# Small keys' softmax sums as 32 by 32 tiles, and linear attention's transposes moved between the halves of the shifted pair scores

### Which function is being tuned?

```python
# linear attention, 16 heads of 16
q, k = relu(q), relu(k)
z   = 1.0 / (einsum('bhnd,bhd->bhn', q, k.sum(axis=2) + EPS) + EPS)
kv  = einsum('bhnd,bhnc->bhdc', k, v)
out = einsum('bhnd,bhdc->bhnc', q, kv) * z[..., None]
x   = x + out.reshape(B, N, D) @ Wout + bout
# cross attention, 16 heads of 16, 77 keys
scores = einsum('bhid,bhjd->bhij', q, k) * scale      # q from x, k and v from the context
attn   = softmax(where(context_mask, scores, max_neg))
x      = x + einsum('bhij,bhjd->bhid', attn, v).reshape(B, N, D) @ Wo
```

### What was edited?

O2 and V2 shrink from 128 columns (V2: 16 heads of 16) to two heads of 16 per 32-partition strip, masked by A4 and A2 (which of two neighbouring heads a partition belongs to) in place of HM16 and BM. The one 128 by 128 matmul per group becomes four matmuls of 32 rows by 32 columns, one for each strip j. Group g = 1 writes its outputs one column strip further on (`home`), so the eight small tiles of both groups lie in eight different places of the array, and both groups' column-tiled matmuls now come ahead of all small ones. Each group gets a bank of its own (denominators 4 and 5, weighted values 6 and 7), the rows of wo are loaded in the shifted order, and the transposes of xn2 go from bank 6 to bank 3. TensorE transposes `otok` between the shifted pair scores of g = 0 and g = 1, and ScalarE copies them ahead of all five exponentials.

```diff
@@ GpSimd
-                pool.tensor_tensor(O2[par][:], BM[:], column(VALID2, b).broadcast_to([P, P]), ALU.mult).then_inc(g_one, 1)
+                pool.tensor_tensor(O2[par][:], A2[:, :, None].broadcast_to([P, 2, HD]), column(VALID2, b)[:, :, None].broadcast_to([P, 2, HD]),
+                                   ALU.mult).then_inc(g_one, 1)
@@ VectorE
-                vec.scalar_tensor_tensor(out=V2[par][:], in0=ps[:, 2, D:2 * D].rearrange("p (h i) -> p h i", h=H),
-                                         scalar=column(VALID2, b), in1=HM16[:, :, None].broadcast_to([P, H, HD]),
+                vec.scalar_tensor_tensor(out=V2[par][:].rearrange("p g a i -> p (g a) i"), in0=ps[:, 2, D:D + 2 * 2 * HD].rearrange("p (q i) -> p q i", i=HD),
+                                         scalar=column(VALID2, b), in1=A4[:, :, None].broadcast_to([P, 4, HD]),
                                          op0=ALU.mult, op1=ALU.mult).then_inc(v_v2, 1)
...
-                vec.scalar_tensor_tensor(out=o2[:], in0=ps[:, 4, :], scalar=-1.0, in1=rden[:], op0=ALU.mult, op1=ALU.mult).then_inc(v_o2, 1)
+                vec.scalar_tensor_tensor(out=o2[:].rearrange("p (g n) -> p g n", g=2), in0=ps[:, 6:8, 0:N], scalar=-1.0,
+                                         in1=rden[:].rearrange("p (g n) -> p g n", g=2), op0=ALU.mult, op1=ALU.mult).then_inc(v_o2, 1)
@@ ScalarE
                     sc.activation(mrow[:], ps[:, 3, 0:N // 2].bitcast(BF16), ACT.Copy).then_inc(a_m, 1)
                     ge(act, p_av, b)
-                    exponentials(b, CHUNKS[0])
                 if s:
                     act.wait_ge(p_oT, b + 2)
...
                 if t_:
-                    for c in CHUNKS[1:]:
+                    for c in CHUNKS:
                         exponentials(b, c)
@@ TensorE
+            def home(j, g):
+
+                c = (j + g) % NPAIR
+                return slice(32 * c, 32 * c + 32)
+
             def denominators(b, par):
 
                 pe.wait_ge(g_one, b + 1)
+                pe.wait_ge(a_e, exps_until(b, 0))
                 for g in range(2):
-                    o = slice(g * N, (g + 1) * N)
                     for j in range(NPAIR):
-                        if g == 0:
-                            pe.wait_ge(a_e, exps_until(b, max(2, 1 + j)))
-                        te.matmul(ps[32 * j:32 * j + 32, 5, o], O1[par][:].rearrange("p a i -> p (a i)"), expT[:, 1 + j, g, :],
+                        if g == 0 and j > 1:
+                            pe.wait_ge(a_e, exps_until(b, 1 + j))
+                        te.matmul(ps[home(j, g), 4 + g, 0:N], O1[par][:].rearrange("p a i -> p (a i)"), expT[:, 1 + j, g, :],
                                   start=True, stop=False)
-                    last = te.matmul(ps[:, 5, o], O2[par][:], expT[:, 0, g, :], start=False, stop=True)
+                for g in range(2):
+                    for j in range(NPAIR):
+                        last = te.matmul(ps[home(j, g), 4 + g, 0:N], O2[par][32 * j:32 * j + 32].rearrange("p a i -> p (a i)"),
+                                         expT[32 * j:32 * j + 32, 0, g, :], start=False, stop=True)
                 last.then_inc(p_den, 1)
 
             def weighted_values(b, par):
...
-                        te.matmul(ps[32 * j:32 * j + 32, 4, o], V1[par][:, g * NPAIR + j].rearrange("p a i -> p (a i)"),
+                        te.matmul(ps[home(j, g), 6 + g, 0:N], V1[par][:, g * NPAIR + j].rearrange("p a i -> p (a i)"),
                                   expT[:, 1 + j, g, :], start=True, stop=False)
-                    last = te.matmul(ps[:, 4, o], V2[par][:, g * HG:(g + 1) * HG].rearrange("p h i -> p (h i)"), expT[:, 0, g, :],
-                                     start=False, stop=True)
+                for g in range(2):
+                    for j in range(NPAIR):
+                        last = te.matmul(ps[home(j, g), 6 + g, 0:N], V2[par][32 * j:32 * j + 32, g].rearrange("p a i -> p (a i)"),
+                                         expT[32 * j:32 * j + 32, 0, g, :], start=False, stop=True)
                 last.then_inc(p_av, 1)
...
                     pe.wait_ge(g_kbd, b + 1)
-                    shifted_pairs(b, par)
+                    shifted_pairs(b, par, 0)
                 if s:
                     pe.wait_ge(v_o, b + 2)
                     transpose_tiles(0, otok, p_oT)
                 if t_:
+                    shifted_pairs(b, par, 1).then_inc(p_sT, 1)
                     shifted_rest(b, par)
...
                     pe.wait_ge(v_xn[1], b + 2)
-                    transpose_tiles(6, xn2, p_xn[1])
+                    transpose_tiles(3, xn2, p_xn[1])
...
                     pe.wait_ge(a_xn[1], b + 2)
-                    ge(pe, v_o2, b + 1)
+                    ge(pe, v_rd, 2 * b + 2)
                     queries(4, 4, xn2T, v_xl[1], b + 2, p_q2)
```

More of the change, by code:

```diff
@@ L110, in attention_phase @@
         BM = sb("BM", [P, P], F32)
-        HM16 = sb("HM16", [P, H], F32)
+        A4 = sb("A4", [P, 4], F32)
         A2 = sb("A2", [P, 2], F32)
@@ L180, in attention_phase @@
         O1 = [sb(f"O1{i}", [P, 2, HD], F32) for i in range(2)]
-        V2 = [sb(f"V2{i}", [P, H, HD], F32) for i in range(2)]
-        O2 = [sb(f"O2{i}", [P, P], F32) for i in range(2)]
+        V2 = [sb(f"V2{i}", [P, 2, 2, HD], F32) for i in range(2)]
+        O2 = [sb(f"O2{i}", [P, 2, HD], F32) for i in range(2)]
         q2T = [sb(f"q2T{i}", [P, KC, N], F16) for i in range(2)]
@@ L422, in _ @@
             pool.tensor_copy(BM[:].rearrange("p (h i) -> p h i", h=HG), HM[:, :, None].broadcast_to([P, HG, HD]))
-            pool.tensor_copy(HM16[:].rearrange("p (g h) -> p g h", g=2), HM[:, None, :].broadcast_to([P, 2, HG]))
             pool.tensor_copy(A2[:], HM[:, 0:2]).then_inc(g_c, 1)
@@ L427, in _ @@
                 pool.tensor_tensor(A2[:], A2[:], HM[:, 2 * j:2 * j + 2], ALU.add).then_inc(g_c, 1)
+            gp.wait_ge(g_c, 10)
+            pool.tensor_copy(A4[:].rearrange("p (g a) -> p g a", g=2), A2[:, None, :].broadcast_to([P, 2, 2])).then_inc(g_c, 1)
             gp.wait_ge(a_mk, 2)
@@ L445, in score_constants @@
                                        pattern=[[-2, 2], [-1, 2], [0, JA]], channel_multiplier=1).then_inc(g_c, 1)
-                    gp.wait_ge(g_c, 11 + j)
-            gp.wait_ge(ld_w, 16 * 8)
+                    gp.wait_ge(g_c, 12 + j)
+            gp.wait_ge(ld_w, 16 * 10)
             def body(b, par, h):
@@ L633, in small_values @@
                 dve.wait_ge(p_v, b + 1)
-                vec.scalar_tensor_tensor(out=V2[par][:], in0=ps[:, 2, D:2 * D].rearrange("p (h i) -> p h i", h=H),
-                                         scalar=column(VALID2, b), in1=HM16[:, :, None].broadcast_to([P, H, HD]),
+                if only(b, 0):
+                    dve.wait_ge(g_c, 11)
+                vec.scalar_tensor_tensor(out=V2[par][:].rearrange("p g a i -> p (g a) i"), in0=ps[:, 2, D:D + 2 * 2 * HD].rearrange("p (q i) -> p q i", i=HD),
+                                         scalar=column(VALID2, b), in1=A4[:, :, None].broadcast_to([P, 4, HD]),
                                          op0=ALU.mult, op1=ALU.mult).then_inc(v_v2, 1)
@@ L655, in exact_quotient @@
                 ge(dve, a_o2T, b)
-                vec.tensor_tensor(o2[:], ps[:, 5, :], rden[:], ALU.mult).then_inc(v_rd, 1)
+                vec.tensor_tensor(o2[:].rearrange("p (g n) -> p g n", g=2), ps[:, 4:6, 0:N], rden[:].rearrange("p (g n) -> p g n", g=2),
+                                  ALU.mult).then_inc(v_rd, 1)
                 dve.wait_ge(v_rd, 2 * b + 1)
@@ L735, in body @@
                     dve.wait_ge(a_xn[1], b + 2)
-                    low(6, xn2T, NUP, v_xl[1])
+                    low(3, xn2T, NUP, v_xl[1])
                 if there(b - 1):
@@ L768, in _ @@
             sc.preload_act_table_set("natural_log_exp_and_others")
-            for n, w in enumerate((wout, wq, wo)):
+            for n, w in enumerate((wout, wq)):
                 act.dma_start(wa[:, (3 + n) * KC * D:(4 + n) * KC * D].rearrange("p (k n) -> p k n", k=KC),
                               w.rearrange("(k p) n -> p k n", p=P)).then_inc(ld_w, 16)
+            act.dma_start(wa[:, 5 * KC * D:5 * KC * D + D], wo[0:P, :]).then_inc(ld_w, 16)
+            act.dma_start(wa[32:P, 5 * KC * D + D:6 * KC * D], wo[P:2 * P - 32, :]).then_inc(ld_w, 16)
+            act.dma_start(wa[0:32, 5 * KC * D + D:6 * KC * D], wo[2 * P - 32:2 * P, :]).then_inc(ld_w, 16)
             def high_attention_weights(half):
@@ L812, in quotient @@
                 ge(act, v_o2, b)
-                sc.activation(rden[:], ps[:, 5, :], ACT.Ln).then_inc(a_ln, 1)
+                sc.activation(rden[:].rearrange("p (g n) -> p g n", g=2), ps[:, 4:6, 0:N], ACT.Ln).then_inc(a_ln, 1)
                 act.wait_ge(a_ln, b + 1)
@@ L873, in body @@
                 if s:
-                    copy_xn(1, b + 1, 6, xn2T[0], NUP)
+                    copy_xn(1, b + 1, 3, xn2T[0], NUP)
                 if only(b, NB - 1):
@@ L891, in _ @@
```

(20 more changed lines are left out.)

### What does the profiler show before the change?

The page is one execution under the profiler, slowest core; times in us unless marked ns, Lnnn a source line. Parts: engine busy times, 40 slices in busy tenths (PEclk is TensorE's granted clock), DMA queues, the critical chain, the costliest instruction groups (busy, mean ns, idle before and its releaser), DMA issues. The chain is left out here.

```text
span 2491.4 us, 60018 instructions
## 1 busy us (share of the span) xinstructions
PE 2417.1 (97%) x20282; PEld 1537.7 (62%) x20282; DVE 2049.2 (82%) x3663; ACT 1294.7 (52%) x2063; POOL 814.9 (33%) x1339
## 2 busy tenths in 40 slices
PE   6999999999999999999999889999999899989999
PEld 4676666667766666777666544444444344448888
DVE  6888877888888788888878878888999999986665
ACT  4444444444444444444444457776888744443332
POOL 4444444444444444444444312222554500000000
PEclk9999999999999999999999989999999999999999
DMA  3111111111111111111111057776988799999996
GB/s 100 42 37 41 37 40 36 41 41 41 37 41 37 40 36 41 41 37 40 40 37 36 27 193 266 263 267 221 288 288 287 267 334 303 305 329 330 332 335 250
DMA packets 165020, 361.48 MB, mean 145 GB/s; under 512 B 17387, under 2 KB 57899, under 8 KB 164984
## 3 DMA queue, kind: packets, MB, share of 16 engines
q1 hardware_dynamic: 141128, 293.11, 35.7%
q10 hardware_dynamic: 23856, 67.91, 6.8%
HBM read 184.79 MB, written 176.16 MB: 145 GB/s over the span
## 5 line engine op out<-in xcount | busy, mean ns | idle before, releaser
L1784 PE MATMUL ps<-R,wh 128*128 (+1 forms) x2304 | 697.8, 381 | 7.6 <-DVE R L1477 4.2
L1784 PE MATMUL ps<-R,wl 128*128 (+1 forms) x1152 | 438.4, 381 | 0.0
L1784 PEld LDWEIGHTS ps<-R,wh 128*128 128x128 f16 x2304 | 226.1, 98 | 301.0 <-issue 20.9
L1859 PE MATMUL ps<-wh,R 128*128 128x256 f16 x1536 | 253.8, 274 | 3.7 <-DVE R L1639 3.7
L1859 PE MATMUL ps<-wl,R 128*128 128x256 f16 x768 | 210.4, 274 | 0.0
L796 ACT ACTIVATE expT<-ps 128x512 f32<-128x512 f32 x320 | 170.1, 607 | 63.7 <-PE ps L956 63.3
L595 DVE TENSOR_REDUCE mtile<-ps 128x16 bf16<-128x1280 f32 x128 | 191.0, 1492 | 11.5 <-PE ps L931 11.4
L358 POOL TENSOR_TENSOR ve<-mv,epst 128x2 f32<-128x2 f32 x192 | 38.4, 200 | 495.2 <-DVE mv L499 495.2
L1784 PEld LDWEIGHTS ps<-R,wl 128*128 128x128 f16 x1152 | 113.1, 98 | 129.6 <-issue 1.9
L1731 ACT ACTIVATE uq<-ps,sc 128x1024 int16<-128x1024 f32 x96 | 106.9, 1114 | 141.0 <-PE ps L1784 129.9
L1746 ACT ACTIVATE R<-R 128x1024 f16<-128x1024 int16 x96 | 94.4, 1046 | 155.4 <-PE ps L1859 145.9
(11 more groups left out here) (238 smaller groups left out, 5665.8 us busy)
## 6 DMA issues: line engine op xcount, KB each, us to landing
gate_scratch<-gs ACTq DMA_DIRECT2D x96, 512.0 KB, 3.0
product_scratch<-gs SPq DMA_DIRECT2D x96, 512.0 KB, 4.2
R<-product_scratch SPq DMA_DIRECT2D x96, 512.0 KB, 6.3
gf<-gate_scratch SPq DMA_DIRECT2D x48, 512.0 KB, 4.6
gs<-gate_scratch SPq DMA_DIRECT2D x48, 512.0 KB, 4.7
level_scratch<-gz SPq DMA_DIRECT2D x96, 256.0 KB, 3.2
xf<-level_scratch SPq DMA_DIRECT2D x96, 256.0 KB, 3.4
xin<-in_x SPq DMA_DIRECT2D x64, 256.0 KB, 2.6
```

Of the source, the lines that this page charges most:

```text
L1784: last = te.matmul(o, lhs[:, w, col:col + P], tokens(n, k, part), start=(k == 0 and q == 0), stop=(k == KC - 1 and q == 2))
L1859: last = te.matmul(o, lhs[par][:, c0:c0 + P], rhs[:, 2, w0:w0 + D], start=(k == 0 and q == 0), stop=(k == FT - 1 and q == 2))
```

### What were the times without the change?

| | before |
|---|---|
| time, median of 3 | 2492.46 us (2492.31 to 2492.47) |
| the profiled execution's own time | 2493.15 us |
| its span | 2491.4 us |
| granted TensorE clock, mean | 0.992 |
| PE busy | 2417.1 us (97%) |
| DVE busy | 2049.2 us (82%) |
| ACT busy | 1294.7 us (52%) |
| POOL busy | 814.9 us (33%) |

### What happened to the run time?

The edit saved 3.7% of the run time.

| | before | after |
|---|---|---|
| time, median | 2492.39 us (2489.77 to 2492.47) | 2400.06 us (2397.92 to 2402.37) |
| ratio to before | | 0.9632, 95% interval 0.9616 to 0.9649 |
| profiled execution's own time, span | 2493.15, 2491.4 us | 2397.92, 2396.2 us |
| mean granted TensorE clock | 0.992 | 0.99 |

The kernel is 92.3 us faster, 3.7%. The mean clock is the same to 0.002, so the time comes from the instruction streams. Beside the experiments the kernel before was timed again, with medians of 2492.63 us and, for one of them, 2491.47; their ratios refer to those.

What follows compares the result with a forecast made beforehand. The prediction took TensorE to set the attention phase's pace: 1.15 us less per batch in the two sums, times 64 = 74 us off 2492.5, with the order's gain and cost about equal, gives 2418 us, between 2383 and 2454.

Steps and rivals of the forecast that it cites:

- TensorE's stream counts in full: Attention phase: TensorE, busy 298.54 of 300 us, sets the pace; time off its stream counts per batch if VectorE can follow.
- the second four column-tiled matmuls: In each softmax sum: estimated 0.48 us after 0.57 for the first four, since no change of tile form lies between.
- The change of form in front of the small tiles: In each softmax sum, entering the 32x32 tiles after the column-tiled matmuls: 0.1 us more.
- case of full overlap: Both softmax sums: all eight small tiles run together in 0.43 us; 3.16 us per batch, 1.54 less, 2394 us in all.
- by halves: Both softmax sums: two tiles sharing a row strip take turns, 0.86 us; 4.02 us per batch, 0.68 less, 2449 us in all.
- about the middle: Both softmax sums: 1.15 us less per batch, taken between full overlap and no overlap of shared strips.
- the closed gap: In front of the output projection: earlier transposes and copy close 8.0 us of idle time in 60 batches, 0.13 us each.
- the added change of form: Transposes between the halves of the pair scores: one more change of tile form, costing about as much as 0.13 us.
- Per batch times 64: Whole kernel: 1.15 us saved per batch, times 64 = 74 us off 2492.5.
- The way to a slower end: Transposes wait for VectorE's quotient, first sums for exponentials, mixed forms drain the array: 0.3 us per batch, 2512 us; slower 0.04.

### Why the prediction held, and where it was off

Main cause: TensorE paces the attention phase, and its two softmax sums shrank from 4.70 to 3.19 us per batch, 1.51 of the 1.55 us by which a body became shorter (21.72 to 20.17 us). The total is 92.3 us (2492.39 to 2400.06), where 74 us had been forecast (2418 us, between 2383 and 2454). Runs that add one part after the other split it; the shares hold for this sequence, as what a part brings depends on what is there already. The kernel before took 2492.6 us when it was timed beside them:

| what is added | time, us | gain, us | both sums, us |
|---|---|---|---|
| kernel before | 2492.6 | | 4.70 |
| order of transposes and copy | 2488.4 | 4.2 | 4.70 |
| a bank for each group, forms still alternating | 2488.4 | 0.0 | 4.70 |
| forms grouped, small keys as full matmuls | 2448.4 | 40.0 | 4.03 |
| small keys as 32x32 tiles, in four places | 2445.6 | 2.7 | 4.00 |
| group 1 shifted, eight places | 2400.1 | 45.5 | 3.19 |

**TensorE's stream counts in full.** The prediction read this from its busy share, 298.54 of 300 us. It holds in the plain bodies, 58 of 63, in which VectorE doesn't also shape the feed-forward weights: 1.51 us off the sums came back in the 1.55 us off the body, with some 0.05 from the order on top.

**Fewer changes of tile form.** The prediction gave the second four column-tiled matmuls 0.48 us, for want of a change between the fours. They took 1.00 - 0.57 = 0.43, the bare streaming. The change of form in front of the small tiles it put at 0.1, and they took 0.59 us, 0.16 above a streaming time. These two errors nearly cancel: that its case of full overlap, 3.16 us, came within 0.03 of the measured 3.19 is in part luck. Regrouping the same matmuls, eight changes per batch down to four, saved 0.67 us per batch and 40.0 us in all, so some 0.17 us for one. With the forms alternating again and the banks kept apart both sums took 4.70 us again, which rules the banks out. The Trainium skill, "TensorEngine Tiling (Array Packing)", section Tiling Modes, says that changing the tiling mode drains the engine, while going to another tile of the same mode does not; the trace agrees, with the 0.17 us and with the weight loads of the kernel before:

```profile
707.35 0.30 PEld L1026 LDWEIGHTS ps<-expT,O 128*128 128x128 f32 x2 [0.41 <-issue]
711.26 0.31 PEld L1011 LDWEIGHTS ps<-wah,xn1T 128*128 128x128 f16 x2
```

Across a change of form the loads start together with the new form's first matmul, 707.35 us. Where full matmuls follow a full one, they start ahead, 711.26 against 711.48.

**Do eight small tiles overlap in full or by halves?** This the prediction left open, 3.16 or 4.02 us for both sums, and took about the middle, 1.15 us off a batch. It was the term that was mis-sized: the answer is full overlap, 3.19 us, and 1.51 off. Eight tiles take 0.59 us, about one streaming of 0.43 and a change of form, though each row strip serves two tiles. With both groups in the same column strips, so that only four places are used, the same instructions took 1.00 us and the kernel 45.5 us more. So it is the distinct place that counts, and sharing a row strip or a column strip costs nothing that these rows show. The Trainium skill, "TensorEngine Tiling (Array Packing)", section Tiling Modes, also says that the tiles work independently of each other; the 0.59 us for eight agree. The same page of the Trainium skill, section Restrictions and Gotchas, says that different row tiles can't use one PSUM bank at the same time; here the four row tiles of a group write to different partitions of one bank and still overlap, 0.59 us for eight, so for writes to separate partitions the measurement decides against it.

**The order of transposes and copy.** The prediction set the closed gap equal to the added change of form, net zero. Alone the order gained 4.2 us (a body 21.72 to 21.65); left out of the changed kernel it cost 8.7 us (2408.8 against 2400.1). Both terms of the net zero were too small. The gap, taken as 0.13 us from the profile's idle time (8.0 us over the batches), is 0.28 by the starts (0.49 against 0.21): a matmul's record lasts 0.38 us where starts are 0.22 apart, so the record covers much of the wait. Entering the 32-row form a second time and leaving it cost 0.23. With the sums shortened, the old order shows its gap in front of the output projection and 0.06 us more in front of the cross queries' low parts. The trace of the run with the order left out shows a chain that fits: the late copy of `otok` delays VectorE's `oT`, this delays GpSimd's work on the keys and the norm's `rstd` behind it by 0.38 us, and VectorE then has no pause left before TensorE needs its low parts. No run changes that chain by itself.

**Per batch times 64.** Full overlap was worked out at 2394 us, and the stretches did shrink as in that case, yet with the order's gain on top the time was 2400. The sum of 1.5 us x 64 is too large for the first three and last two bodies, where VectorE also shapes weights: one of the last went from 22.53 to 21.73 us, 0.80 less, with a new wait of 0.52 us for VectorE. From the first `otok` transposes to the last, 63 bodies, the profiled executions differ by 93.7 us, where 63 times 1.55 would be 97.7. The sums alone brought 2492.6 - 2408.8 = 83.8 us, 1.31 us per batch over 64.

**The way to a slower end** (transposes waiting for VectorE's quotient, later exponentials holding up the sums) did not occur: in the plain bodies of the changed kernel TensorE is busy for 300.00 of 300 us. Changes of form do cost, but the two sums have five of them per batch where they had eight, and the new order adds two.

### What carries over to other kernels?

Issue small matmuls in blocks of one tile form, and give each a place of its own in the array: here blocks gave 40 us with the full matmuls unchanged, small tiles in blocks but only four places next to nothing more (2.7 us), and places of their own another 45.5. Small tiles in alternating forms were not tried. A cyclic shift of the output strips, paid for once by loading the next weight matrix in shifted row order, turns two rounds of four tiles into one of eight. Count such a gain in full only for the batches in which no other engine comes due: the five bodies with more work for VectorE gave 0.55 to 1.25 us and not 1.55. And look at who comes next. In the plain bodies of the changed kernel VectorE finishes the low parts of `xn2T` at 725.14 us and TensorE takes them up at 725.20, the same 0.06 behind as where it had to wait for them. So a further cut of TensorE's work ahead of that point may well not come back in full; this was not tried.

### What did the runs show of the hardware?

For f32 matmuls of 256 columns, four column-tiled ones side by side add 0.43 us (1.00 - 0.57), and a second round of four 32x32 tiles in the same places adds 0.41 (1.00 - 0.59); two full ones take 1.01 us on average with one change of form, so (1.01 - 0.17) / 2 = 0.42 each. One change between column-tiled and full form costs about 0.17 us on average, 40% of such a matmul. Eight 32x32 tiles, two in each row strip and two in each column strip, take 0.59 us with one change of form: one streaming time for all eight. Separate PSUM banks for the two groups, with the forms still alternating, made no difference that the runs can tell (0.9987 of the kernel before with them, 0.9982 without).
